# A vision tower kernel on one core: attention transposes two units behind the scores in place of three, value products three in place of four

## The chip, the cores and the metric

The kernel runs on one core of a Trainium2 chip. The metric is the device time of the whole program in microseconds. One launch does the whole tower: patch embedding, a 16-head attention block, a spectral feed-forward block, a gated convolution block and a mixture-of-experts block with 16 experts and two chosen per token. PE is TensorE, DVE is VectorE, ACT is ScalarE, POOL is GpSimd, SP is SyncE.

## The reference, cut to what matters

There are 16 images of 37 tokens each, 256 features, 16 heads of 16 features. The part that the change touches is the attention:

```python
q, k, v = (proj(Wq), proj(Wk), proj(Wv))        # (16 images, 16 heads, 37, 16)
q = q * cos + _rotate_half(q) * sin
k = k * cos + _rotate_half(k) * sin
scores = jnp.einsum('bhqd,bhkd->bhqk', q, k) * scale
scores = jnp.where(causal[None, None], -jnp.inf, scores)
attn = jax.nn.softmax(scores.astype(jnp.float32), axis=-1)
out = jnp.einsum('bhqk,bhkd->bhqd', attn, v)
out = out.transpose(0, 2, 1, 3).reshape(Bb, Ss, D)
return out @ Wo.T
...
h = h + _L0_attn_ref(_layernorm(h, axis=-1), ...)
h = h + _L0_ffn_ref(_layernorm(h, axis=-1), ...)
h = h + _L1_attn_ref(_layernorm(h, axis=-1), ...)
h = h + _L1_ffn_ref(_layernorm(h, axis=-1), ...)
```

## The kernel before

Each engine has one instruction stream, written out by hand. Nothing is scheduled by a planner: the order of the work on an engine is the order of the lines, and engines wait for one another on counting semaphores.

Activations are held with the features on the partitions and the 592 tokens along the row, in two halves of 296. The attention works on 16 **units** (`UNITS`). Unit u is a pair of images and one half of the heads (`m`, 8 heads). One unit runs through seven steps:

1. PE, **scores** (L668, L673): one product writes the causal mask into a bank, two products add the scores of the two images. They go to one of three `vbank` banks, so PE may be up to three units ahead of DVE.
2. DVE, **maximum** of each row and head (L1219), then the **subtraction** of it (L1222), which empties the bank.
3. ACT, **exponential** (L1061), into one of four buffers `pr[:, u % 4]`.
4. DVE, **sum** (L1234) and **reciprocal** (L1237). DVE does them for unit u-1 after the maximum and the subtraction of unit u.
5. POOL, **normalising multiply** (L469), which raises `probs_normal`.
6. PE, four **transposes** (L697) of the unit, behind a wait for `probs_normal`; then ACT **copies** them out of the bank (L1054).
7. PE, sixteen **value products** (L710, shown as x16 in the trace), behind a wait for that copy. Every second unit ACT copies two finished image pairs to `oT` (L1069).

PE goes through these in a loop over u. In one pass it issues the scores of unit u, then the transposes of unit u-3, then the value products of unit u-4. In pass 2 the products for the biases of later stages (L683 to L690, most with one output column) stand between. There are 20 passes: the last four issue no scores. In passes 16 to 19 the first steps of the next stage are mixed in: the output projection of the first half (`wo`) in pass 16, the mean for its layer norm in pass 17, the variance and the spectral products in pass 19. ACT has a loop of the same 20 passes: the copy of unit u-3, the exponential of unit u, in passes 0 to 5 some head splits of the keys (L1031), and the copy of `oT`. Its squares and its deviation (square root) for the layer norm follow in passes 18 and 19. DVE and POOL have loops over the units alone, and DVE's part of the layer norm between mean and square is the centring (L1153).

Of the kernel before, what the change touches and what calls it, by code (L numbers as in the profile page):

```python
# [60 lines left out]
UNITS = [(t, m) for t in range(DUOS) for m in range(DB)]  # L61
# [82 lines left out]
def vit_tower_kernel(nc, patches, spec_w, spec_c, tok_w, tok_add, tok_sel, attn_w, wo_w, consts, vecs,  # L144
# [3 lines left out]
    with ctx:  # L148
# [3 lines left out]
        def sem(name):  # L152
            return ctx.enter_context(nc.semaphore(name))
# [130 lines left out]
        def c(name, rows=P):  # L284
            at, n = CONST[name]
            return cst[0:rows, at:at + n]

        def vcol(name, m):
            at, _ = VEC[name]
            return vec[:, at + m:at + m + 1]  # L290
# [34 lines left out]
        pv_done = sem("pv_done")  # L325
# [203 lines left out]
        def _(pe):  # L529
            order = {"v": 0, "a": 0}  # L530

            def fill(key):

                if key in VNUM:
                    n = VNUM[key]
                    assert n == order["v"], (key, n, order)
                    order["v"] += 1
                    if n >= VBANKS:
                        pe.wait_ge(v_read, n - VBANKS + 1)
                    return vb(key)  # L540
                n = ANUM[key]
                assert n == order["a"], (key, n, order)
                order["a"] += 1
                if n >= ABANKS:
                    pe.wait_ge(a_read, n - ABANKS + 1)
                return ab(key)
# [13 lines left out]
            def mean(n, h, src, blocks):  # L560

                linear(("mean", n, h), fill(("mean", n, h))[:, 0:HALF], [means] * blocks,
                       [src[:, k, cols(h)] for k in range(blocks)])
# [7 lines left out]
            def read_out(*key):  # L571

                if key in VNUM:
                    pe.wait_ge(v_read, VNUM[key] + 1)
                else:
                    pe.wait_ge(a_read, ANUM[key] + 1)

            def dense(name, h, blocks, w, src, depth, first=0):

                for m in blocks:  # L580
                    linear((name, h, m), fill((name, h, m))[:, 0:HALF],
                           [w[:, k, first + m * P:first + (m + 1) * P] for k in range(depth)],
                           [src[:, k, cols(h)] for k in range(depth)])
# [74 lines left out]
                    mm.then_inc(a_full, 1)  # L658

            pe.wait_ge(bf16_consts, 2)  # L660
            for u in range(len(UNITS) + 4):
                if u < len(UNITS):
                    t, m = UNITS[u]
                    if t in (0, DUOS // 2):
                        pe.wait_ge(k_split, 2 * (2 * t // DUOS) + m + 1)
                        pe.wait_ge(q_ready, 2 * (2 * t // DUOS) + m + 1)
                    b = fill(("score", u))
                    nc.tensor.matmul(b[:, 0:nsc].rearrange("p (e n) -> p e n", e=HPB), maskb[:, :],  # L668
                                     identb[0:SEQ, 0:SEQ].unsqueeze(1).to_broadcast([SEQ, HPB, SEQ]),
                                     start=True, stop=False, skip_group_check=True)  # L670
                    for x in range(2):
                        c0 = (2 * t + x) * SEQ
                        mm = nc.tensor.matmul(b[KEYS * x:KEYS * x + SEQ, 0:nsc].rearrange("p (e n) -> p e n", e=HPB),  # L673
                                              qT[:, m, c0:c0 + SEQ], kheads[:, m, :, c0:c0 + SEQ],
                                              start=False, stop=True, skip_group_check=True)
                    mm.then_inc(v_full, 1)
                if u == 2:

                    pe.wait_ge(rest_in, 10 * 16)
                    b = fill(("biases",))  # L680
                    for m in range(DB):
                        for k in range(IB):
                            mm = nc.tensor.matmul(b[:, m:m + 1], fcw[:, k, m * P:(m + 1) * P], vcol("ln_b", k),  # L683
                                                  start=k == 0, stop=k == IB - 1)

                    for m in range(DB):
                        for k in range(IB):
                            nc.tensor.matmul(b[:, DB + EXPERTS + m:DB + EXPERTS + m + 1], outw[:, k, m * P:(m + 1) * P],
                                             vcol("cproj_b", k), start=k == 0, stop=k == IB - 1)
                    nc.tensor.matmul(b[:, DB:DB + EXPERTS], c("ones", 1), routerb[:, :], start=True, stop=True  # L690
                                     ).then_inc(v_full, 1)
                if 0 <= u - 3 < len(UNITS):
                    w = u - 3
                    b = fill(("pt", w))
                    pe.wait_ge(probs_normal, w + 1)
                    for a in range(HPB // 2):
                        mm = nc.tensor.transpose(b[:, a * P:(a + 1) * P],  # L697
                                                 pr[:, w % 4, 2 * a:2 * a + 2, :].rearrange("p e n -> p (e n)"), ident)
                    mm.then_inc(a_full, 1)
                if 0 <= u - 4 < len(UNITS):  # L700
                    w = u - 4
                    t, m = UNITS[w]
                    pe.wait_ge(a_read, ANUM["pt", w] + 1)
                    if m == 0 and t >= 2:
                        pe.wait_ge(o_ready, t - 1)

                    for x in range(2):
                        for a in range(HPB // 2):
                            at = 2 * HD * a
                            mm = nc.tensor.matmul(obank[t % 2][at:at + 2 * HD, (2 * m + x) * SEQ:(2 * m + x + 1) * SEQ],  # L710
                                                  vals[:, 2 * t + x, HPB // 2 * m + a, :], prT[:, w % 2, a, x, :],
                                                  start=True, stop=True, skip_group_check=True)
                    mm.then_inc(pv_done, 1)


                if u == len(UNITS):
                    pe.wait_ge(wo_in, 16)
                    dense("wo", 0, range(DB), wo, oT, DB)
                elif u == len(UNITS) + 1:
                    read_out("wo", 0, 1)  # L720
                    mean(1, 0, hT, DB)
                elif u == len(UNITS) + 3:
                    var(1, 0, DB)
                    dense("ffn", 0, range(DB), specm[:, :, :], cen, DB)

# [255 lines left out]
        def _(act):  # L981
# [54 lines left out]
            for m in range(DB):  # L1036
                split_keys(0, m, range(HPB))
                act.wait_ge(vals_zero, 1)
                for g in range(2 * m, 2 * m + 2):
# [4 lines left out]
                            vals[rows_of, VIMAGES * g:VIMAGES * (g + 1), :, x * HD:(x + 1) * HD],  # L1044
                            b[rows_of, :].rearrange("p (i a d) -> p i a d", i=VIMAGES, d=HD), ACT.Copy)
                    copied.then_inc(a_read, 1)
            for u in range(len(UNITS) + 4):
                if 0 <= u - 3 < len(UNITS):
                    w = u - 3
                    b = take(("pt", w))  # L1050
                    if w >= 2:
                        act.wait_ge(pv_done, w - 1)
                    turned_probs = b[:, :].rearrange("p (a i n) -> p a i n", a=HPB // 2, i=2)
                    nc.scalar.activation(prT[:, w % 2], turned_probs[:, :, :, 0:SEQ], ACT.Copy).then_inc(a_read, 1)  # L1054
                if u < len(UNITS):
                    act.wait_ge(v_read, VNUM["score", u] + 1)
                    if u == 0:
                        act.wait_ge(pads_zero, 1)
                    if u >= 4:
                        act.wait_ge(a_full, ANUM["pt", u - 4] + 1)  # L1060
                    nc.scalar.activation(pr[:, u % 4, :, 0:SEQ], sc[:, u % 2], ACT.Exp, scale=HD ** -0.5  # L1061
                                         ).then_inc(probs_ready, 1)
                if u < len(SPLITS):
                    for m, heads in SPLITS[u]:
                        split_keys(1, m, heads)
                if 0 <= u - 4 < len(UNITS) and UNITS[u - 4][1] == 1:
                    t = UNITS[u - 4][0]
                    act.wait_ge(pv_done, u - 3)
                    nc.scalar.activation(oT[:, :, 2 * t * SEQ:2 * (t + 1) * SEQ],  # L1069
                                         obank[t % 2][:, 0:4 * SEQ].rearrange("p (m n) -> p m n", m=2),  # L1070
                                         ACT.Copy).then_inc(o_ready, 1)
                if u == len(UNITS) + 2:
                    square(1, 0, DB)
                elif u == len(UNITS) + 3:
                    deviation(1, 0, DB)
            square(2, 0, DB)
            deviation(2, 0, DB)
# [511 lines left out]
```

## Time and profile before

| | before |
|---|---|
| median of 3 runs | 334.42 us (333.13 to 336.44) |
| the profiled execution's own time | 332.83 us |
| its span | 331.0 us |
| PE busy | 288.9 us, 87% of the span |
| DVE, ACT, POOL busy | 175.2, 114.4, 106.0 us |
| mean granted PE clock | 0.912 |

The profiled execution is 1.6 us faster than the median of the runs. Busy times are shares of the whole span, and the stages differ: the attention loop with its 16 units lies at about 59 to 98 us, the chain of dense products and norms follows until about 175 us, the routing until about 195 us, and the experts' loop after that. PE's busy time counts pipelined matmuls, whose ends are modelled.

### The profile page before, as it was taken

The numbers are of one execution on the slowest core, as the hardware profiler recorded it, in microseconds if no ns is written. First come the engines' busy times: TensorE is split into PE (matmuls) and PEld (weight loads), VectorE is DVE, ScalarE is ACT, GpSimd is POOL, SyncE is SP. The second block draws the span as 40 slices with busy tenths as digits, with TensorE's granted clock in tenths as the row PEclk, the third lists the DMA queues.
The fourth block names the chain that finished last, engine by engine and source line by source line (L and its number), as shares of the span: only waits on it lengthen the run. The fifth ranks groups of instructions, "written<-read, shape, count | busy, mean of one in ns | idle before, by whom it ended". The sixth has DMA issues, their size and how long they took to land.

```text
span 331.0 us, 9149 instructions
## 1 busy us (share of the span) xinstructions
PE 288.9 (87%) x3259; PEld 189.6 (57%) x3259; DVE 175.2 (53%) x437; ACT 114.4 (35%) x298; POOL 106.0 (32%) x117
## 2 busy tenths in 40 slices
PE   4999979999999999999999279999999999997400
PEld 3866668745566777777778155555555555554300
DVE  0200885668837746243513745666766666664440
ACT  1012247956551351154405203343344333333000
POOL 4000010424450002041000077777777770000550
PEclk9999999969999999999995558999999999999555
DMA  7992000000099930000283213998965898710240
GB/s 238 378 409 105 0 0 2 3 1 2 2 346 409 397 135 1 0 0 2 52 306 148 75 24 74 366 384 280 329 197 190 284 288 291 272 30 19 72 143 10
DMA packets 25596, 51.85 MB, mean 157 GB/s; under 512 B 9201, under 2 KB 14223, under 8 KB 25311
## 3 DMA queue, kind: packets, MB, share of 16 engines
q1 hardware_dynamic: 22974, 48.07, 40.6%
q0 software_dynamic: 2592, 3.38, 4.0%
q8 instruction: 20, 0.33, 0.4%
q14 instruction: 10, 0.07, 0.1%
HBM read 46.27 MB, written 5.18 MB: 155 GB/s over the span
## 4 chain that ended last, share of the span: by engine, by line
PE 76%; DVE 11%; issue 3%; POOL 3%; DMA 2%; ACT 2%; SPq 0%; DVEq 0%; ACTq 0%; POOLq 0%
PE bank L552 22%; PE bank L905 15%; PE bank L923 14%; PE bank L673 3%; DVE rstd L1160 3%; PE bank L595 3%; PE bank L697 3%; POOL mid L518 2%; PE bank L787 2%; PE bank L655 2%; PE bank L913 2%; PE bank L790 1%; PE bank L668 1%; PE bank L710 1%; PE bank L894 1%
## 5 line engine op out<-in xcount | busy, mean ns | idle before, releaser
L500 POOL DMA_INDIRECT front<-x_rows,source x66 | 63.7, 965 | 53.8 <-DVEq L1405 34.0
L905 PE MATMUL bank<-wexp,keym 128*32 128x256 f32 x592 | 41.0, 396 | 2.9 <-DVE bias L1439 1.1
L552 PE MATMUL bank<-flows,front 128*128 128x296 f32 x144 | 39.0, 417 | 2.4 <-DVE rot L1202 1.1
L923 PE MATMUL bank<-wexp,keym 128*32 128x256 f32 x592 | 40.5, 390 | 0.0
L1126 ACT ACTIVATE keym<-keym 128x256 f32<-128x256 f32 x52 | 21.7, 417 | 48.8 <-DVE keym L1451 43.9
L552 PEld LDWEIGHTS bank<-flows,front 128*128 128x128 f32 x144 | 26.8, 190 | 12.4 <-DVE rot L1202 1.6
L905 PEld LDWEIGHTS bank<-wexp,keym 128*32 128x32 f32 x592 | 17.4, 112 | 21.7 <-DVE keym L1448 8.0
L1425 DVE STREAM_TRANSPOSE keym<-keym 128x64 f32<-128x64 f32 x53 | 13.0, 245 | 30.9 <-PE bank L905 21.2
L1451 DVE TENSOR_TENSOR keym<-keym,bias 128x256 f32<-128x256 f32 x52 | 22.2, 426 | 7.4
L1431 DVE COPY keym<-bank 128x256 f32<-128x256 f32 x53 | 22.1, 418 | 2.2 <-PE bank L923 2.2
L518 POOL DMA_INDIRECT mid<-slot_rows,slot x10 | 9.4, 944 | 37.5 <-POOLq L514 34.8
L1448 DVE STREAM_TRANSPOSE keym<-bank 128x256 f32<-128x256 f32 x52 | 21.2, 407 | 0.0
L923 PEld LDWEIGHTS bank<-wexp,keym 128*32 128x32 f32 x592 | 16.9, 111 | 6.9 <-issue 0.5
L1160 DVE RECIPROCAL rstd<-std 128x296 f32<-128x296 f32 x8 | 16.0, 2000 | 8.2 <-ACT std L996 8.2
L913 PEld LDWEIGHTS bank<-keym,cst 128*32 128x32 f32 x424 | 11.5, 110 | 14.6 <-DVE keym L1431 12.1
L1107 ACT ACTIVATE flows<-bank 128x64 f32 x53 | 11.8, 223 | 20.8 <-PE bank L913 20.4
L1153 DVE SCALAR_TENSOR_TENSOR flows<-bank,flows 128x592 f32<-128x592 f32 x8 | 6.2, 775 | 22.6 <-PE bank L552 22.6
L913 PE MATMUL bank<-keym,cst 128*32 128x64 f32 x424 | 16.8, 227 | 1.2 <-DVE keym L1431 1.1
L1031 ACT ACTIVATE wexp<-kr,cst 128x296 f32<-128x296 f32 x32 | 14.6, 528 | 8.8 <-POOL kr L462 8.7
L469 POOL TENSOR_TENSOR mid<-mid,rden 128x296 f32<-128x296 f32 x16 | 11.0, 688 | 19.4 <-DVE rden L1237 19.4
L552 PE MATMUL bank<-front 128*128 128x296 f32 x64 | 16.9, 411 | 0.0
L1113 ACT ACTIVATE keym<-front 128x64 f32 (+1 forms) x54 | 13.0, 240 | 9.2 <-POOLq L496 9.2
(183 smaller groups left out, 462.1 us busy)
## 6 DMA issues: line engine op xcount, KB each, us to landing
wexp<-in_experts SPq DMA_DIRECT2D x12, 2048.0 KB, 13.6
front<-in_experts SPq DMA_DIRECT2D x2, 2048.0 KB
mid<-in_experts SPq DMA_DIRECT2D x2, 2048.0 KB, 8.3
slot_rows<-zerot SPq DMA_DIRECT2D x1, 2176.0 KB, 23.1
mid<-in_patches SPq DMA_DIRECT2D x2, 888.0 KB, 9.1
slot_rows<-flows SPq DMA_DIRECT2D x53, 32.0 KB
front<-x_rows,source POOLq DMA_INDIRECT x66, 4.0
front<-in_inproj_w SPq DMA_DIRECT2D x1, 1024.0 KB
```

The source lines that it names most:

```text
L500: nc.gpsimd.indirect_dma_start(out=xs[:, n, :], out_offset=None, in_=x_chunks, in_offset=bass.IndirectOffsetOnAxis(source[:, n:n + 1], 0)) ...
L518: nc.gpsimd.indirect_dma_start(out=g[0:ROWS[t], t, :], out_offset=None, in_=slot_rows, in_offset=bass.IndirectOffsetOnAxis(slot[0:ROWS[t], ...
L552: mm = nc.tensor.matmul(dst, l, r, start=k == 0, stop=k == len(pairs) - 1)
L905: mm = nc.tensor.matmul(up_bank[j * SUB:(j + 1) * SUB, 0:CH], xsT_now[:, k * SUB:(k + 1) * SUB], w1[:, k, j * CH:(j + 1) * CH], start=k == ...
L913: mm = nc.tensor.matmul(y_bank[j * SUB:(j + 1) * SUB, 0:DB * SUB], c("foldm"), ypart[:, j * DB * SUB:(j + 1) * DB * SUB], start=True, stop ...
L923: mm = nc.tensor.matmul(part_bank[j * SUB:(j + 1) * SUB, 0:D], hidT[:, m * SUB:(m + 1) * SUB], w2[:, m, :], start=x == 0, stop=x == HB // ...
L1031: kk = nc.scalar.activation(kheads[:, m, e, cols(h)], kr[:, m, :], ACT.Copy, scale=c("headmask")[:, e:e + 1])
L1126: nc.scalar.activation(hidT, biased, ACT.Relu).then_inc(hid_ready, 1)
L1160: then(nc.vector.reciprocal(rstd[:, h, :], std[:, h, :]))
L1431: nc.vector.tensor_copy(ypart, part_bank[:, 0:D]).then_inc(parts_ready, 1)
L1448: nc.vector.transpose(turned, up_bank[:, 0:CH]).then_inc(up_turned, 1)
L1451: nc.vector.tensor_tensor(biased.rearrange("p (m t) -> p m t", t=SUB), turned.rearrange("p (m t) -> p m t", t=SUB), bias[:, bass.ds(i, 1), ...
```

## The change

The lag of the transposes behind the scores goes from three units to two, the lag of the value products from four to three, on PE and on ACT alike. Both loops lose a pass (19 in place of 20). The variance, the spectral products and the deviation, which stood in the last pass, stand in the last but one of before. The loops of DVE and POOL, the buffers and the banks stay as they are.

```diff
-            for u in range(len(UNITS) + 4):
+            for u in range(len(UNITS) + 3):
                 if u < len(UNITS):
                     t, m = UNITS[u]
...
-                if 0 <= u - 3 < len(UNITS):
-                    w = u - 3
+                if 0 <= u - 2 < len(UNITS):
+                    w = u - 2
                     b = fill(("pt", w))
                     pe.wait_ge(probs_normal, w + 1)
...
-                if 0 <= u - 4 < len(UNITS):
-                    w = u - 4
+                if 0 <= u - 3 < len(UNITS):
+                    w = u - 3
                     t, m = UNITS[w]
                     pe.wait_ge(a_read, ANUM["pt", w] + 1)
...
-                elif u == len(UNITS) + 3:
+                if u == len(UNITS) + 2:
                     var(1, 0, DB)
                     dense("ffn", 0, range(DB), specm[:, :, :], cen, DB)
...
-            for u in range(len(UNITS) + 4):
-                if 0 <= u - 3 < len(UNITS):
-                    w = u - 3
+            for u in range(len(UNITS) + 3):
+                if 0 <= u - 2 < len(UNITS):
+                    w = u - 2
                     b = take(("pt", w))
...
-                if 0 <= u - 4 < len(UNITS) and UNITS[u - 4][1] == 1:
-                    t = UNITS[u - 4][0]
-                    act.wait_ge(pv_done, u - 3)
+                if 0 <= u - 3 < len(UNITS) and UNITS[u - 3][1] == 1:
+                    t = UNITS[u - 3][0]
+                    act.wait_ge(pv_done, u - 2)
...
                 if u == len(UNITS) + 2:
                     square(1, 0, DB)
-                elif u == len(UNITS) + 3:
                     deviation(1, 0, DB)
```

On PE at the start of the loop, behind the products for the biases (L688, L690); L668 and L673 are the scores of a unit, L697 the transposes, L710 the value products:

```order
 L688 MATMUL bank<-vec,outw 128x1 x8
 L690 MATMUL bank<-routerb,cst 128x16
-L668 MATMUL bank<-identb,maskb 128x296
-L673 MATMUL bank<-wexp,flows 37x296 x2
-L697 MATMUL bank<-cst,mid 128x128 x4
+L697 MATMUL bank<-cst,mid 128x128 x4
+L668 MATMUL bank<-identb,maskb 128x296
+L673 MATMUL bank<-wexp,flows 37x296 x2
+L697 MATMUL bank<-cst,mid 128x128 x4
+L710 MATMUL bank<-mid,wexp 32x37 x8
```

The transposes of unit 0 now stand ahead of the scores of unit 3, and the first value products ahead of the scores of unit 4, a pass earlier each.

On PE at the end of the loop; the first L552 rows are the mean of the layer norm, `keym` the variance, `specm` the spectral products:

```order
 L552 MATMUL bank<-flows,cst 128x296 x2
-L697 MATMUL bank<-cst,mid 128x128 x4
-L710 MATMUL bank<-mid,wexp 32x37 x16
+L710 MATMUL bank<-mid,wexp 32x37 x8
 L552 MATMUL bank<-keym,cst 128x296 x2
 L552 MATMUL bank<-flows,specm 128x296 x4
```

Between the mean and the variance stood the transposes of one unit and the value products of two; now the value products of one unit stand there.

On ACT early in the loop; L1061 is the exponential, L1031 the splitting of the keys, L1054 the copy of the transposed probabilities:

```order
 L1061 ACTIVATE mid<-mid 128x8x37
 L1031 ACTIVATE wexp<-kr,cst 128x296 x3
+L1054 ACTIVATE mid<-bank 128x296
 L1061 ACTIVATE mid<-mid 128x8x37
 L1031 ACTIVATE wexp<-kr,cst 128x296 x3
```

The copy of unit 0 now stands ahead of the exponential of unit 2, not of unit 3, and so it goes on for the units after it.

## Rows read from the trace of the kernel before

**Rows 1.** The page: the granted PE clock in 40 slices of 8.3 us.
```profile
PEclk9999999969999999999995558999999999999555
```

**Rows 2.** The chain that ended last: start, duration, engine, tile, line.
```profile
79.36 0.63 PE bank L673 x4
79.99 0.59 PE bank L697 x4
...
97.02 0.65 ACT keym L992
```

**Rows 3.** Timeline, one unit in the steady loop: start, duration, engine, line, operation [idle before].
```profile
79.06 0.30 PE L668 MATMUL bank<-identb,maskb 37*128 37x296 bf16 x1
...
79.29 0.70 PE L673 MATMUL bank<-wexp,flows 128*37 128x296 f32 x4
...
79.92 0.66 PE L697 MATMUL bank<-cst,mid 128*128 128x128 f32 x4
...
80.03 0.47 DVE L1219 TENSOR_REDUCE smax<-bank 128x8 f32<-128x296 f32 x1 [0.15 <-PE bank L673]
...
80.50 0.34 PE L710 MATMUL bank<-mid,wexp 128*32 128x37 f32 x16
...
80.61 0.42 ACT L1054 ACTIVATE mid<-bank 128x296 f32<-128x296 f32 x1 [0.84 <-PE bank L697]
...
80.78 0.30 PE L668 MATMUL bank<-identb,maskb 37*128 37x296 bf16 x1
80.92 0.45 DVE L1234 TENSOR_REDUCE psums<-mid 128x8 f32<-128x296 f32 x1
...
81.03 0.46 ACT L1061 ACTIVATE mid<-mid 128x296 f32<-128x296 f32 x1
...
81.40 0.20 DVE L1237 RECIPROCAL rden<-psums 128x8 f32<-128x8 f32 x1
...
81.64 0.66 PE L697 MATMUL bank<-cst,mid 128*128 128x128 f32 x4
81.68 0.69 POOL L469 TENSOR_TENSOR mid<-mid,rden 128x296 f32<-128x296 f32 x1 [1.03 <-DVE rden L1237]
```

**Rows 4.** Timeline, POOL's release of PE in a later stage.
```profile
142.20 1.44 POOL L486 TENSOR_TENSOR keym<-keym 128x592 f32<-128x592 f32 x1 [5.76 <-ACT keym L992]
...
143.69 1.26 PE L552 MATMUL bank<-keym,cst 128*128 128x296 f32 x4 [0.23 <-POOL keym L486]
```

**Rows 5.** Timeline, the first units after the products for the biases.
```profile
67.03 0.42 PE L668 MATMUL bank<-identb,maskb 37*128 37x296 bf16 x1
...
68.52 1.11 PE L697 MATMUL bank<-cst,mid 128*128 128x128 f32 x4
...
69.57 0.42 PE L668 MATMUL bank<-identb,maskb 37*128 37x296 bf16 x1
...
72.17 0.30 PE L668 MATMUL bank<-identb,maskb 37*128 37x296 bf16 x1
```

**Rows 6.** Timeline, the mean and the variance behind the loop.
```profile
94.86 1.26 PE L552 MATMUL bank<-flows,cst 128*128 128x296 f32 x4
...
96.17 0.78 DVE L1153 SCALAR_TENSOR_TENSOR flows<-bank,flows 128x592 f32<-128x592 f32 x1 [1.44 <-PE bank L552]
...
97.58 0.28 ACT L1069 ACTIVATE flows<-bank 128x148 f32<-128x148 f32 x1
...
97.82 1.24 PE L552 MATMUL bank<-keym,cst 128*128 128x296 f32 x4 [0.40 <-ACT keym L992]
97.87 1.28 ACT L996 ACT_TABLE_LOAD   x1
```

**Rows 7.** Windows: length, busy us (instructions) of PE, PEld, DVE, ACT, POOL, then PE clock, DMA.
```profile
41.00:42.00 1.00, 0.34 (x2) 0.00 (x0) 0.95 (x4) 0.00 (x0) 0.00 (x0) 1.00 0.00 0
...
65.00:66.00 1.00, 1.00 (x6) 1.00 (x6) 0.00 (x0) 1.00 (x4) 0.00 (x0) 0.50 0.00 0
...
71.00:72.00 1.00, 1.00 (x16) 0.77 (x18) 0.79 (x2) 0.29 (x2) 0.00 (x0) 0.70 0.00 0
```

## The prediction

> **What bounds the kernel now.** I read the chain of waits first. From 67 to 97 us it stays on PE: it alternates between the scores (L673) and the transposes (L697) of each unit, then leaves by way of the squares on ACT (L992) for the next stage [rows 2]. So PE sets the pace of the loop, and the length of the loop passes on to the end.
>
> The timeline of one steady unit shows the pace. Mask products start at 79.06 and again at 80.78, so a unit takes 1.72 us [rows 3]. Inside it, with T the start of a unit's mask product on PE: transposes at T + 0.86 (79.92), value products at T + 1.44 (80.50), the next unit at T + 1.72. From the transposes to the next unit PE needs 1.72 - 0.86 = 0.86 us. PE never waits in these units; there are 11 of them at this pace.
>
> The same rows give the way of a unit through the other engines. DVE takes the maximum at T + 0.97 (80.03), as soon as the scores end. After it, in order, come the subtraction, the sum and the reciprocal of the unit before, which ends at 81.40 + 0.20 = 81.60. POOL's multiply runs from 81.68 to 82.37, that is until **T + 3.31**. It is the multiply of unit u-1 if T belongs to unit u. DVE works nearly without pause: its turn from 80.03 to 81.60 is 1.57 us, and it waits 0.15 us for PE's next scores. So DVE cannot be much earlier than it is.
>
> **The change, part by part.** Call T(u) the start of unit u on PE.
>
> *1. The new wait on PE.* The multiply of unit u-1 ends at T(u) + 3.31. Before, the transposes of unit u-1 are issued in pass u+2. In the rows that is 79.06 + 1.72 + 1.72 + 0.86 = 83.36, some 0.99 us after POOL has ended (82.37). Now they are issued in pass u+1, at 81.64 if nothing waited, 0.73 us too early. PE gets them 0.05 us after POOL's end at the earliest: the one place where POOL is named as PE's releaser has POOL ending at 142.20 + 1.44 = 143.64 and PE starting at 143.69 [rows 4]. So the transposes start at T(u) + 3.36. The scores after next start 0.86 us later:
>
> T(u+2) = T(u) + 3.36 + 0.86 = T(u) + 4.22.
>
> Two units now take 4.22 us in place of 3.44, so one wait of 0.78 us per two units (one pass of 1.72, the next of 2.50, or any other division with the same sum). The pace is 2.11 us a unit. Before, the same loop ran over three units, 4.22 / 3 = 1.41 us each, and lay under PE's own 1.72.
>
> In pass 2 and pass 3 the transposes of units 0 and 1 find POOL ready (the biases take PE until 67.03, while the probabilities wait). In pass 4 the slow clock (below) hides it too. Passes 5, 7, 9, 11, 13 and 15 wait: 6 x 0.78 = **4.7 us**. Pass 16 has no scores, so its transposes (unit 14) would start at once; the multiply ends at T(15) + 3.31, and T(16) is T(15) + 2.50, so they wait 3.36 - 2.50 = **0.9 us** more. In pass 17 the output projection covers the wait.
>
> What is queued behind a waiting transpose on PE: the value products of unit u-3, ready long since, and the next scores. DVE waits for those, and nothing else is late by itself.
>
> *2. The first transposes and value products, a pass earlier.* They are not added work, since PE issues the same instructions in all. But they now stand ahead of the scores of unit 4, and what leaves in exchange stood between the mean and the variance: one set of transposes, one of value products. There PE waits anyway. The mean starts at 94.86, the centring on DVE at 96.17, the squares at 97.02, the variance at 97.82 [rows 2, 6]: 2.96 us, with 0.40 us of it idle on PE even now. That chain does not get shorter when PE has less to do in it. So the moved work costs its full length in front and gives nothing back behind. In front PE runs at half clock: the granted clock is 0.50 from about 65 us and rises within 71 to 72 us, after the products for the biases [rows 7]. At that clock a set of transposes takes 69.57 - 68.52 = 1.05 us [rows 5]. The value products I take at 0.35: 0.28 at full clock [rows 3], at most twice that. Together **1.4 us**. Against that, unit 4 took 72.17 - 69.57 = 2.60 us before, mostly at the slow clock, and begins 1.4 us later now, so most of it runs at the full one: about 2.2, **minus 0.4**.
>
> *3. ACT.* The copy of unit u-2 now stands ahead of the exponential of unit u, and it waits for the transposes. In a pass without a wait these start at T(u) + 0.86 and take 0.66, the copy 0.42 and the exponential 0.46 [rows 3], so the exponential ends near T(u) + 2.5. DVE takes the sum of unit u at T(u+1) + 0.97 + 0.89 (80.92 - 80.03), which is T(u) + 3.6. In a pass with the wait both ends are 0.78 us later. It fits with 1.1 us to spare and costs nothing. Where this cover is thin is in passes 3 to 5, in which ACT splits keys too: if they eat it, DVE's sum is late, then POOL, then the transposes (rival D).
>
> *4. The end.* In the last pass the square root's table load (97.87, 1.28 us) waited for the last copy to `oT` (97.58 to 97.86) [rows 6]. This copy now comes before the squares: **minus 0.1**. Queues: no DMA moves on SP or POOL; the loads of experts 1 to 3 hang on the last scores and those of expert 0 on the last value products, go with the loop, and are needed 90 us later.
>
> Sum: 4.7 + 0.9 + 1.4 - 0.4 - 0.1 = **+6.5 us**. Bounds of the unknowns: the release of PE by POOL at 0 to 0.15 us instead of 0.05 (seven times, -0.3 to +0.7), the moved work at 1.3 to 1.6. So 6.1 to 7.4 without clock effects.
>
> *The clock.* PE will be idle for 0.78 us in 4.22. The trace shows PE much emptier without a fall: from 41 to 42 us it is busy 0.34 us of 1.00, and the clock is 1.00 [rows 7]. So I leave the clock of the loop as it is, and the sum at +6.5. A rule speaks against it: the Trainium skill, TensorE: Matmul & The Clock Gate, section "A second HAM failure mode: psum-queue depth-cycling", says that frequent small idle times between groups of matmuls let the clock swing between its two levels, and in "Part 4: PE-mode transpose" that transposes do not count as busy in the same way. By that rule the sum would be between +11 and +16.
>
> **Against the times.** 332.83 + 6.5 = 339.3 on the scale of the profiled execution. It lies 1.6 us under the median shown, and I forecast a median: 334.42 + 6.5 = **340.9 us**.
>
> **The rivals.**
>
> *A, the forecast, 0.77.* PE waits for POOL in the loop.
>
> *B, no wait, hence no slowdown that can be told, 0.09.* The mechanism: each unit's multiply is done when PE comes to the transposes. Then only part 2 and the end are left, 1.4 - 0.4 - 0.1 = +0.9, **335.3 us**. For it: the loop has four buffers and three banks, and the scores still go ahead of the wait. Against it: the multiply is 0.73 us late, DVE has 0.15 us of idle per unit to give, and nothing on the way from scores to multiply is removed. It decides if the way T to T + 3.31 shrinks to 2.53 or less; each 0.1 us less takes 0.7 us off the sum.
>
> *C, the clock falls in the loop, 0.10.* For it: the fall at 65 us came with PE busy 1.00, in the products with a single column [rows 7]; a loop with a wait has less work per time than now. Against it: 41 to 42 us. Price: at the half clock a unit without value products took 69.57 - 67.03 = 2.54 us [rows 5], with them 2.9. If half of the 12 units after unit 4 ran so, 6 x (2.9 - 2.11) = 4.7 more; if all, 9.5: **345.6 to 350.4 us**.
>
> *D, ACT turns late as well, 0.04.* In passes 3 to 5 ACT has a copy, an exponential, up to three key splits and now and then a copy to `oT` to do: 0.42 + 0.46 + 1.4 + 0.28 = 2.6 us in a pass of 2.1 to 2.5. Its delay may reach 3 x 0.5 = 1.5 us. If the 1.1 us are used up before (a late copy holds the exponential behind it), up to 1.5 us come on top once: **342.4 us**. That the change does nothing at all is ruled out by the order on PE, which has the transposes a pass earlier.
>
> **The numbers.** The likeliest time is A's 340.9. Its own spread is the bounds above, the 1.6 us between the profiled execution and the median, and up to 1.5 us from where in the later slices the clock of 0.5 begins and ends once all is shifted [rows 1]: 337.6 to 344.5. That holds D and nearly all of A, about 8 in 10, and leaves out B and C. Changes under 1% (3.3 us) are what a measurement of this kernel can hardly tell from none. Slower by over 1% (above 337.8): nearly all of A, C and D, 0.88. Within 1%: B and the low edge of A, 0.10. Faster: 0.02, B with a shorter stretch at half clock.
>
> **What would show it.** In the profile of the changed kernel: idle time of PE before L697 with POOL's `mid` (L469) as releaser, some 5.5 us over about seven waits of 0.7 to 0.9; a unit at 2.1 us on average; DVE's idle before the maximum risen by 0.4 us a unit; the distance from mean to variance still near 3.0 us; more idle on PE in it; the granted clock 1.00 in the loop after 72 us. Wrong would make it: waits on PE that name ACT, a clock of 0.50 in the loop, or POOL's multiply ending less than 2.6 us after T.

## The result and the profile after

The changed kernel takes 341.66 us (median, 341.0 to 344.84), against 333.77 us before (332.91 to 336.44, the runs shown ahead and one more). The ratio is 1.0252, with a 95% interval of 1.0203 to 1.0302: 7.9 us slower. A second measurement on another chip gave 341.23 against 333.0 us, 1.0234 (1.0195 to 1.0273). The forecast was 340.9 us.

The page of the changed kernel, its PE line and its granted clock (compare [rows 1]):

```profile
PE 290.1 (86%) x3259; PEld 189.6 (56%) x3259; DVE 175.1 (52%) x437; ACT 114.3 (34%) x298; POOL 106.4 (31%) x117
...
PEclk9999999769999999999997756999999999999555
```

Each engine's busy time is that of before within 1.3 us, while the span grew by 8.2. So most of the time went into waiting. Who PE waited for from 58 to 108 us (total us, times, longest), first in the kernel before:

```profile
PE bank L552 <- DVE flows L1250: 0.8, 1, 0.8
PE bank L552 <- ACT keym L992: 0.4, 1, 0.4
PE bank L710 <- ACT mid L1054: 0.2, 1, 0.2
```

and then in the changed one:

```profile
PE bank L697 <- POOL mid L469: 5.6, 7, 0.8
PE bank L552 <- ACT keym L992: 1.4, 1, 1.4
```

The wait of the transposes for POOL was absent before, and that of the variance for ACT was 0.4 us. (The wait for `flows` comes later than 108 us in the changed kernel.) The chain that ended last shows it in order of time. Before, it alternated between scores and transposes on PE alone [rows 2]. Now it goes by way of POOL once in every two units:

```profile
84.16 0.63 PE bank L697 x4
...
85.29 0.65 PE bank L673 x4
...
87.62 0.70 POOL mid L469
88.45 0.63 PE bank L697 x4
...
97.95 0.70 POOL mid L469
98.79 0.63 PE bank L697 x4
99.69 2.19 PE bank L552 x8
```

Between 85.94 (end of the scores at L673) and 87.62 lie the maximum, the subtraction, the sum and the reciprocal on DVE (the sum and reciprocal being those of the unit before). The timeline of such a pair of units (compare [rows 3], which is one unit of 1.72 us):

```profile
80.70 0.30 PE L668 MATMUL bank<-identb,maskb 37*128 37x296 bf16 x1
...
81.67 0.47 DVE L1218 TENSOR_REDUCE smax<-bank 128x8 f32<-128x296 f32 x1 [0.98 <-PE bank L673]
...
82.44 0.30 PE L668 MATMUL bank<-identb,maskb 37*128 37x296 bf16 x1
...
83.04 0.20 DVE L1236 RECIPROCAL rden<-psums 128x8 f32<-128x8 f32 x1
83.33 0.69 POOL L469 TENSOR_TENSOR mid<-mid,rden 128x296 f32<-128x296 f32 x1 [1.87 <-DVE rden L1236]
...
84.16 0.63 PE L697 MATMUL bank<-cst,mid 128*128 128x128 f32 x4 [0.79 <-POOL mid L469]
...
84.72 0.34 PE L710 MATMUL bank<-mid,wexp 128*32 128x37 f32 x16
...
84.99 0.30 PE L668 MATMUL bank<-identb,maskb 37*128 37x296 bf16 x1
```

Units start at 80.70, 82.44 and 84.99. The pair takes 4.29 us in place of 3.44. The multiply ends at 83.33 + 0.69 = 84.02 and PE starts 0.14 us later; the value products (L710), whose inputs were copied before this wait began, stand behind it.

A second profile of each kernel allows a comparison in which the slow clock around the first units is equally long: 3.4 us in both, against 6.8 us before and 10.2 us after in the first pair. (These lengths are added up from the granted clock of windows of 1 us; the expectations below have 3, 6.4 and 10.1 us for the same stretches.) Distances in us, by the starts of PE's rows:

| stretch | before, 2nd | changed, 2nd | more | before, 1st | changed, 1st | more |
|---|---|---|---|---|---|---|
| first scores to unit 5 | 11.19 | 12.37 | 1.2 | 12.71 | 15.08 | 2.4 |
| unit 5 to the transposes of pass 16 | 18.95 | 24.93 | 6.0 | 18.95 | 24.94 | 6.0 |
| these to the mean | 3.74 | 5.31 | 1.6 | 3.74 | 3.73 | 0.0 |
| mean to the end of the span | 236.8 | 236.0 | -0.8 | 236.1 | 236.7 | 0.6 |

The loss lies between the first scores and the mean of the layer norm. What follows differs by 0.6 us one way and 0.8 the other, so it shows no loss.

### The profile page after: what moved, and what is told of

It reads as the page before. It is cut to its first block, busy times and chain, and to the rows that moved or that the text cites. A ratio compares the mean times of both kernels' runs of the same rounds, so it can differ in the third digit from the quotient of the medians.

```text
span 339.2 us, 9149 instructions
## 1 busy us (share of the span) xinstructions
PE 290.1 (86%) x3259; PEld 189.6 (56%) x3259; DVE 175.1 (52%) x437; ACT 114.3 (34%) x298; POOL 106.4 (31%) x117
## 4 chain that ended last, share of the span: by engine, by line
PE 72%; DVE 13%; issue 4%; POOL 4%; DMA 3%; ACT 1%; SPq 0%; DVEq 0%; ACTq 0%; POOLq 0%
PE bank L552 22%; PE bank L905 15%; PE bank L923 14%; DVE rstd L1159 3%; PE bank L673 2%; PE bank L787 2%; POOL mid L518 2%; PE bank L655 2%; PE bank L913 2%; PE bank L697 2%; PE bank L595 2%; DMA mid<-in_spec_c 1%; POOL mid L469 1%; PE bank L790 1%; PE bank L894 1%
## 5 line engine op out<-in xcount | busy, mean ns | idle before, releaser
L905 PE MATMUL bank<-wexp,keym 128*32 128x256 f32 x592 | 41.6, 400 | 3.2 <-DVE bias L1438 1.1
L552 PE MATMUL bank<-flows,front 128*128 128x296 f32 x144 | 39.0, 417 | 2.3 <-DVE rot L1201 1.1
L923 PE MATMUL bank<-wexp,keym 128*32 128x256 f32 x592 | 40.8, 390 | 0.0
L552 PEld LDWEIGHTS bank<-flows,front 128*128 128x128 f32 x144 | 26.8, 190 | 12.4 <-DVE rot L1201 1.6
L518 POOL DMA_INDIRECT mid<-slot_rows,slot x10 | 9.4, 942 | 38.2 <-POOLq L514 35.4
L1031 ACT ACTIVATE wexp<-kr,cst 128x296 f32<-128x296 f32 x32 | 14.6, 527 | 8.8 <-POOL kr L462 8.7
L552 PE MATMUL bank<-front 128*128 128x296 f32 x64 | 16.9, 411 | 0.0
```

The lines of the kernel that those rows point to most:

```text
L518: nc.gpsimd.indirect_dma_start(out=g[0:ROWS[t], t, :], out_offset=None, in_=slot_rows, in_offset=bass.IndirectOffsetOnAxis(slot[0:ROWS[t], ...
L552: mm = nc.tensor.matmul(dst, l, r, start=k == 0, stop=k == len(pairs) - 1)
L905: mm = nc.tensor.matmul(up_bank[j * SUB:(j + 1) * SUB, 0:CH], xsT_now[:, k * SUB:(k + 1) * SUB], w1[:, k, j * CH:(j + 1) * CH], start=k == ...
L923: mm = nc.tensor.matmul(part_bank[j * SUB:(j + 1) * SUB, 0:D], hidT[:, m * SUB:(m + 1) * SUB], w2[:, m, :], start=x == 0, stop=x == HB // ...
L1031: kk = nc.scalar.activation(kheads[:, m, e, cols(h)], kr[:, m, :], ACT.Copy, scale=c("headmask")[:, e:e + 1])
```

## The experiments

**1. The way through DVE and POOL made shorter, in both kernels.** Sum, reciprocal and multiply are done for one head of eight; the other probabilities stay unnormalised. Both kernels then give the same data, so their whole times can be compared.

```diff
-                p8 = pr[:, u % 4, :, 0:SEQ]
+                p8 = pr[:, u % 4, 0:1, 0:SEQ]
...
-                    then(nc.vector.tensor_reduce(psums[:, w % 2, :], pr[:, w % 4, :, 0:SEQ], AX.X, ALU.add))
+                    then(nc.vector.tensor_reduce(psums[:, w % 2, 0:1], pr[:, w % 4, 0:1, 0:SEQ], AX.X, ALU.add))
```

The kernel before with this:

> The kernel before, with DVE's sum and reciprocal and POOL's multiply done for one head of eight: the probabilities of the other seven heads stay unnormalised, so later data and the number of expert tiles differ, and the whole time can only be compared with the other kernels that leave out the same. It is the control. All theories: PE sets the pace at 1.72 us a unit, no wait of L697 for POOL, and the distance from the first scores after the products for the biases to the mean (L552) stays 27.8 us.

The changed kernel with this:

> The changed kernel with the same part left out (sum, reciprocal and multiply for one head of eight). Theory: the whole loss comes from the multiply ending 0.8 us too late, and from the transposes moved ahead of unit 4. With the way through DVE and POOL shorter by about 0.9 us the waits of L697 for POOL go from 5.6 us to under 0.3, the pace is 1.72 us a unit, and the distance from the end of the products for the biases to the mean is 29.1 us (27.8 + 1.2 of moved work), so it stays 1.1 us slower than before_short. Rival (the lag itself costs, by the order on PE or ACT): 2.1 us a unit as now, distance 35 us, 7 us slower than before_short. Rival (the earlier transposes give their time back at the end of the loop): equal to before_short within 0.3 us.

Measured: 333.17 us (ratio to the kernel before 0.9996, 0.9961 to 1.0030) and 335.56 us (1.0089, 1.0046 to 1.0132), 2.4 us apart (1.1 expected) in place of 7.9. The changed kernel's waits on PE from 62 to 108 us:

```profile
PE bank L552 <- ACT keym L992: 1.4, 1, 1.4
PE bank L697 <- POOL mid L469: 0.8, 1, 0.8
PE bank L552 <- DVE flows L1249: 0.7, 1, 0.7
```

Six of the seven listed waits are gone, and units start 1.72 and 1.82 us apart in turn, 3.54 us a pair in place of 4.29. The 0.1 us over PE's own 3.44 is still POOL's release, too short for the list:

```profile
83.79 0.24 POOL L469 TENSOR_TENSOR mid<-mid,rden 128x37 f32<-128x37 f32 x1 [1.58 <-DVE rden L1236]
...
84.18 0.63 PE L697 MATMUL bank<-cst,mid 128*128 128x128 f32 x4
```

The multiply ends at 84.03 and the transposes start 0.15 us later, 2.70 us after their unit's mask product (81.48): the way lost 0.76 us (3.46 before this edit), and the pair 0.75. So the order on PE and on ACT costs nothing that these rows show beyond the moved work; the late multiply costs. One long wait stayed, against the expectation of under 0.3 us: that of pass 16, 0.82 us. Its transposes follow the last value products with no scores between, so they come 0.86 us sooner than in any other pass. From the scores of unit 15 to these transposes it is 2.71 us, against 1.74 in the control, 1.0 us more; five pairs add 0.5, and the moved work about 1.2 (below). That is 2.7 us for the 2.4 measured. The rival that the earlier transposes give their time back at the end of the loop is out. The control's own distance from the biases to the mean was 28.6 us, not 27.8, with a slow clock of 10.2 us in place of 6.8.

**2. POOL's multiply alone made shorter.** The first line of that edit only; output as in the two kernels above.

> The changed kernel with POOL's multiply alone cut to one head of eight (sums and reciprocals whole). Output data as in before_short. If the multiply then takes 0.2 us in place of 0.69, theory: a pair of units takes 4.29 - 0.49 = 3.80 us, each of seven waits of L697 falls from 0.79 to 0.30, their sum from 5.6 to 2.2, and the distance from the products for the biases to the mean is 35.0 - 3.4 = 31.6 us. Rival (PE waits for something else that hides behind POOL, DVE's turn for instance): waits of 0.6 us or more are left, with DVE as releaser.

Measured: the multiply takes 0.24 us, 0.45 less; 338.71 us (2 runs, ratio to the kernel before 1.0176, 1.0103 to 1.0248). A waiting transpose in the loop:

```profile
79.99 0.24 POOL L469 TENSOR_TENSOR mid<-mid,rden 128x37 f32<-128x37 f32 x1 [1.78 <-DVE rden L1236]
...
80.38 0.63 PE L697 MATMUL bank<-cst,mid 128*128 128x128 f32 x4 [0.26 <-POOL mid L469]
...
81.21 0.30 PE L668 MATMUL bank<-identb,maskb 37*128 37x296 bf16 x1
```

A pair of units takes 3.85 us (4.29 - 0.45 = 3.84), the waits 2.4 us in six (expected 2.2): five of 0.26 and, in pass 16, one of 1.11, longer than before since pass 15 no longer waits. POOL remains the releaser at every one. So each 0.1 us by which the multiply comes sooner takes 0.1 us off a pair. The distance from the biases to the mean fell to 32.7 us instead of 31.6. From unit 5 to the transposes of pass 16 it fell by 2.7 us (24.94 to 22.27), which is six times 0.44, not seven times 0.49: the rest of the shortfall lies in the first units, with more of the slow clock behind the biases.

**3. The value products put ahead of the transposes in each pass of PE.** All work is kept.

```diff
                 if 0 <= u - 3 < len(UNITS):
                     w = u - 3
                     ...
                     mm.then_inc(pv_done, 1)
                 if 0 <= u - 2 < len(UNITS):
                     w = u - 2
                     b = fill(("pt", w))
```

> The changed kernel with the value products of unit u-3 put ahead of the transposes of unit u-2 in each pass of PE. All work is kept. Theory: what stands behind the waiting transposes is ready long since, so 0.28 us of work moves into each wait: waits of 0.51 in place of 0.79, a pair of units 4.01 in place of 4.29, 35.0 - 7 x 0.28 = 33.1 us from the products for the biases to the mean, 339.7 us in all (2.0 under the changed kernel, 6 over the kernel before). Rival (DVE or ACT already sets the pace of 2.15 us a unit): no change, 341.7.

Measured: 339.35 us (339.7 expected), ratio to before 1.0190 (1.0139 to 1.0240). That is 2.3 us under the changed kernel's 341.66, or 1.7 us if each is taken against the kernel before that ran beside it (6.2 and 7.9 over). A pair takes 4.03 us (4.01 expected). PE waits 2.9 us for POOL (seven times, 0.4 at most) in place of 5.6, and once 0.5 us for ACT's copy, in pass 16. So DVE and ACT did not set the pace of 2.15 us: the work queued behind the wait did its part.

**4. The transposes alone at the shorter lag.** The value products stay four units behind, with 20 passes on PE and on ACT. Against the changed kernel, on PE:

```diff
-                if 0 <= u - 3 < len(UNITS):
-                    w = u - 3
+                if 0 <= u - 4 < len(UNITS):
+                    w = u - 4
                     t, m = UNITS[w]
                     pe.wait_ge(a_read, ANUM["pt", w] + 1)
```

> Half of the change: the transposes and their copies at a lag of two units, the value products at four as before, 20 passes. Theory: the same seven waits for POOL, 5.6 us in all, since only the transposes wait for it; one set of value products less ahead of unit 4 (0.4 us), so 341.2 us, 0.4 under the changed kernel. Rival (the value products' lag, by way of ACT's copies, is what slows the loop): most of the 7.9 us gone, 335 us or less.

Measured: 341.46 us, ratio 1.0249 (1.0175 to 1.0322), waits for POOL 5.7 us in six: five of 0.8 and one of 1.67 in pass 16. The loss comes with the transposes' lag alone; that of the value products shows no price. The expected 0.4 us against the changed kernel is too little for these runs to show.

**5. The second half of the products for the biases moved to 39 us, in both kernels.** This was to price the slow clock that stood in the sum.

```diff
+                    if h == 0 and m == 0:
+                        pe.wait_ge(rest_in, 10 * 16)
+                        late = obank[1]
+                        for n in range(DB):
+                            for k in range(IB):
+                                nc.tensor.matmul(late[:, 256 + n:257 + n], outw[:, k, n * P:(n + 1) * P],
+                                                 vcol("cproj_b", k), start=k == 0, stop=k == IB - 1)
+                        nc.tensor.matmul(late[:, 264:264 + EXPERTS], c("ones", 1), routerb[:, :], start=True, stop=True)
...
-                    for m in range(DB):
-                        for k in range(IB):
-                            nc.tensor.matmul(b[:, DB + EXPERTS + m:DB + EXPERTS + m + 1], outw[:, k, m * P:(m + 1) * P],
-                                             vcol("cproj_b", k), start=k == 0, stop=k == IB - 1)
```

With the lags of before:

> The kernel before, lags of three and four, with the second half of the products for the biases (L688, L690: 17 products, some 3.1 us at 62 to 67 us) issued between the first query and key products, at about 41 us, where PE waits 1.1 and 0.7 us for DVE; their results go to a free bank. All work is kept. It prices the slow clock that stood in my sum. Theory: the fall to half clock at 65 us comes from the long row of products with one column; with half of it gone it does not come. Saved: 3.1 us of products, 0.4 to 1.2 us for each of units 3 and 4 at full clock, lost about 0.5 to 1.0 at 41 to 45 us: some 4.5 us, 329.5 us. Rival (the clock falls all the same): 2 us or less saved, 332 us.

With the changed lags:

> The changed kernel with the same move of the products for the biases. Theory: at full clock the moved transposes and value products cost 0.86 in place of 1.45 us, but pass 4 is no longer hidden by the slow clock, and waits fall in passes 4 to 16: 5.6 to 6.4 us in sum. So 7 us stay between it and before_early: 336.7 us. Rival (the loss in the loop hangs on the slow clock before it): under 5 us between the two.

Measured: 330.18 us (0.9922, 0.9889 to 0.9955; 329.5 expected) and 338.22 us (1.0176, 1.0114 to 1.0238; 336.7 expected), 8.0 us apart. PE waits 5.1 us for POOL in the second (5.6 to 6.4 expected). The first beats both kernels: **3.0 us under the kernel before**. But the theory behind it failed: the clock fell all the same, from 66.2 to 69.6 us in the first profile and from 64.4 to 74.7 in the second. In the first it fell at 42.3 to 45.7 us as well, 1 us behind the products that were moved there; in the second it did not. What the rows show of the gain is the row of products itself (2.2 us at full clock, 3.2 in the profile with the longer slow stretch), which now lies where PE waited 1.1 and 0.7 us for DVE before: from 36 to 60 us PE waits for DVE no more, and the first scores start 0.6 to 1.0 us later than in the two profiles of the kernel before.

```profile
39.21 1.84 PE L647 MATMUL bank<-vec,outw 128*128 128x1 f32 x16
40.98 0.39 PE L649 MATMUL bank<-routerb,cst 1*128 1x16 f32 x2
41.30 3.36 PE L552 MATMUL bank<-flows,front 128*128 128x296 f32 x8
44.45 4.25 PE L552 MATMUL bank<-outw,front 128*128 128x256 f32 x16
```

**6. All products for the biases moved there, in both kernels.** The first half (`fcw` with `ln_b`) follows at m == 1, also into the free bank, and the job in pass 2 is gone. POOL's work behind the loop waits for the scores of unit 3 instead of the biases.

```diff
+                    if h == 0 and m == 1:
+                        for n in range(DB):
+                            for k in range(IB):
+                                nc.tensor.matmul(late[:, 258 + n:259 + n], fcw[:, k, n * P:(n + 1) * P],
+                                                 vcol("ln_b", k), start=k == 0, stop=k == IB - 1)
```

> Lags of three and four, all products for the biases issued at 39 to 45 us among the query and key products. All work is kept. Clock theory: with no long row of products of one column and width one ahead of the loop, the clock stays at 1.00 through it. PE then waits for POOL's first multiply (about 64.1 us) for 0.6 us, and units 3 to 5 run at full clock: 1.9 us later at 45 us than before_early, 4.4 us gained from there to unit 5, so 2.5 us under it, 327.7 us. Rival (the clock falls in the score and transpose work itself): a stretch at 0.50 is there again, 330 to 332 us.

With the changed lags:

> The changed kernel with the same move of all products for the biases: the cost of the lag without the slow clock in front. Theory: a wait at each second pass from the first transposes on, 0.43 us a unit over about 13 units, 0.9 in the last pass and 0.86 of moved work: 7.3 us more than before_early_all, waits for POOL of 6 to 8 us in sum, 335.0 us. Rival (a loop with waits at the start lets the clock fall by itself): a stretch at 0.50 here and none in before_early_all, and a distance of 10 us.

Measured: 331.06 us (0.9940, 0.9899 to 0.9981) and 338.27 us (1.0135, 1.0092 to 1.0177), 7.2 us apart (7.3 expected), with waits for POOL of 8.3 us in the changed one. Each is 3.3 us over what was expected of it (327.7 and 335.0). The slow clock went along with the products: from 42.7 to 53.0 us in the first profile and from 41.8 to 45.2 in the second. Windows of the first of the two (length, then busy us of PE, PEld, DVE, ACT, POOL, the granted clock, DMA):

```profile
42.00:44.00 2.00, 2.00 (x7) 1.37 (x6) 1.73 (x5) 0.00 (x0) 0.41 (x1) 0.68 0.00 0
44.00:46.00 2.00, 2.00 (x11) 1.84 (x9) 1.91 (x5) 1.51 (x4) 0.40 (x1) 0.50 0.00 0
...
52.00:54.00 2.00, 2.00 (x9) 1.39 (x9) 0.01 (x1) 0.00 (x0) 0.00 (x0) 0.76 0.00 0
```

In the loop of this kernel the clock is 1.00 throughout, and in the changed one with the same move it is 1.00 from 45.2 us to the end of the loop. So the early fall comes with the products with one column and not with the scores and transposes. Moving the first half of them too gains nothing over experiment 5: PE now waits 1.4 us for POOL and 1.0 us for ACT in the first units, and the profiled execution (333.99 us) had 10.2 us of slow clock.

**7. Both kernels once more, unchanged.**

The changed kernel:

> The changed kernel unchanged, for its time and a second profile beside the kernel before on one chip. In the first pair of profiles the slow clock lasted 6.4 us before and 10.1 us after. If the length of that stretch is chance, as the other profiles suggest (2.7 to 10.1 us in kernels of either lag), the median stays 7 to 8 us over the kernel before, and the loss inside the loop from unit 5 on is 5.1 us plus 0.9 in pass 16 again. If the change lengthens it, this profile shows 10 us once more.

The kernel before:

> The kernel before unchanged, for a second profile. In its first profile, from the first scores to the mean of the layer norm takes 35.4 us with a slow-clock stretch of 6.4 us; in before_short 36.9 us with 9.8 us. Theory: PE sets the pace of this loop, so each microsecond at half clock costs about half of one (0.45), and none of it depends on the lag: 33.9 us with a stretch of 3 us, 35.4 with 6.4, 36.9 with 9.8. The changed kernel took 43.75 us with 10.1 and 42.6 with 3.1, only 0.16 per microsecond, since a faster PE waits longer for POOL. Rival (the length of the stretch is not what moves these figures): 35.4 again whatever the stretch. The time ratio to the kernel before is 1.000 within 0.5%.

Measured: 341.23 us against 333.0, and 333.21 against 333.3 us (1.0006, 0.9983 to 1.0029). The slow stretch was 3.4 us long in both. First scores to mean took 33.88 us in the kernel before, as expected, and unit 5 to pass 16 took 6.0 us more in the changed one, in two divisions of nearly the same sum: 7 waits of 0.8 in the first profile, 13 of 0.3 to 1.1 in the second:

```profile
PE bank L697 <- POOL mid L469: 5.8, 13, 1.1
```

The first of these 13 is in pass 4 (0.28 us), which the longer slow clock of the first profile had covered.

The 0.16 us per microsecond of slow clock that I had put down for the changed kernel was wrong, because its second profile holds another fall, at the end of the loop. Without the 1.6 us of that fall (below) it comes to 0.4, as in the kernel before. Its windows:

```profile
95.00:96.00 1.00, 0.25 (x16) 0.13 (x16) 0.62 (x3) 0.77 (x2) 0.45 (x1) 1.00 0.74 147
96.00:97.00 1.00, 0.62 (x4) 0.54 (x4) 0.47 (x2) 0.00 (x0) 0.65 (x2) 0.79 0.94 315
97.00:98.00 1.00, 1.00 (x19) 0.70 (x18) 0.00 (x0) 0.65 (x2) 1.00 (x2) 0.50 1.02 418
```

The wait of pass 16 is the longest (1.14 us here), and PE is busy 0.25 us of the microsecond from 95 to 96. From about 96.6 to 100 us the clock is 0.50, 1.2 GHz; the output projection takes 3.41 us for 2.26. This costs 5.31 - 3.73 = 1.6 us. Of the eight profiles with the transposes two units behind (the changed kernel, its repetition and experiments 1 to 6), three have this fall; of the five with three units, none. The three are those with the longest waits in pass 16: 1.14, 1.46 and 1.67 us, against 1.11 or less in the other five. The wait is long there when pass 15 had a short one or none: in all three the waits of the two passes together are 1.6 to 1.7 us, as in the changed kernel's first profile, where they are 0.79 and 0.84. But a wait alone does not do it. The changed kernel of experiment 6 waits 2.08 us before its first transposes, and the clock stays at 1.00:

```profile
65.00:66.00 1.00, 0.00 (x0) 0.00 (x0) 0.91 (x3) 1.00 (x4) 0.59 (x2) 1.00 0.00 0
66.00:67.00 1.00, 0.33 (x3) 0.36 (x4) 0.97 (x6) 1.00 (x4) 0.52 (x1) 1.00 0.00 0
```

## Why the prediction was right, and where it was not

The forecast was 340.9 us (+6.5); the measured medians are 7.9 and 8.2 us over their kernels before. The time itself came closer (0.8 us off) than the change did (1.4 us), and that is luck: the forecast added its +6.5 to a median of 334.42, and the kernel before has 333.77 with its fourth run.

- **What bounds the loop**: right. PE's own 1.72 us a unit before; the way through DVE and POOL after. Experiments 1 and 2 show it, by two sizes of the shortening (0.76 and 0.45 us in the way, 0.75 and 0.44 in the pair).
- **The new wait** (step 1): the mechanism right, the term too small. The loop was put at 4.22 us a pair and is 4.29, since POOL releases PE 0.14 us after its end here, not 0.05 as in the one row of before [rows 4]. The bound of 0.15 had it. (The rest of the pass takes 0.83 us, not 0.86.) A pair is thus 0.85 us longer than before (4.29 - 3.44), not 0.78, though the wait that the profile lists is 0.79. In pass 16 it is 0.84 for 0.9. From unit 5 to pass 16 the sum had 4.7 + 0.9 = 5.6 us and the profiles 6.0. That pass 4 would be covered by the slow clock held only where this was long.
- **The moved work** (step 2): 1.4 - 0.4 = +1.0 forecast. In the first pair of profiles the transposes take 1.04 us and the value products 0.41, and unit 4 gives back 0.22 us (2.60 to 2.38), not 0.4: +1.2. The +2.4 of the table's first pair holds 1.15 us more, by which the products for the biases took longer (4.99 to 6.14 us), the clock having fallen 1.5 us after their start and not 2.7. In the pair with equally long slow clocks the stretch is +1.2, the 0.3 us wait of pass 4 included. Mean to variance is 2.95 us (105.47 - 102.52) in place of 2.96, as said, with 1.4 us of it idle on PE.
- **ACT** (step 3): in the changed kernel no wait of PE in the loop names it; exponentials end before DVE wants them, but for the last one, for which DVE waits 0.63 us without delay to PE. Experiment 3 shows that no other engine sets the pace.
- **The end** (step 4): mean to deviation 4.23 us (106.75 - 102.52) in place of 4.31, the 0.1 us.
- **The clock**: the step that failed in part. I left it out of the sum. Within the loop it stays at 1.00, as the row at 41 us spoke for, against the rule that the prediction quoted from the Trainium skill, TensorE: Matmul & The Clock Gate. But in three of eight profiles it falls at the end of the loop, where rival C had not looked, for 1.6 us. It comes with the longest waits of pass 16, but a longer wait elsewhere brought none (experiment 7), and no run of its own changes that wait alone: the cause of this fall stays open. Whether transposes count as busy, the other half of the rule, no run here tells apart.

So the loss is 6.0 + 1.2 - 0.1 = 7.1 us from the loop and its ends. The second fall adds about 0.6 on average, which is an estimate (three in eight of 1.6, over profiles of seven different kernels; of the changed kernel's own two profiles one has it). That is 7.7 against 7.9 and 8.2 measured; the rest is within the intervals.

Rival B (no wait) fell with the first row of waits. Experiment 1, with 2.4 us, is near to what it priced (0.9) only once the 1.0 us of pass 16 and the 0.5 us left in the pairs are added. D was not seen.

## What to carry to other kernels

A lag between steps of a software pipeline is slack against the way through the other engines. Take from the trace when the last producer ends, relative to the start of its unit, and compare that with the place where the consumer now stands: 3.31 us against 2.58 us told the outcome, and 3.31 + the release + the rest of the pass, divided by the number of units in the loop, gives the pace. Less lag gains nothing where the drain at the end is held by another chain; and when a step must wait, put the work that is ready ahead of it (about 2 us back here).

## What the runs showed of the hardware that was not expected

- In all thirteen profiles the clock of TensorE fell to half during a row of fp32 products with a single output column or up to 1.7 us behind it, with PE busy in nearly all of the time between (0.83 to 1.00 of each microsecond). The fall moved along when the row was moved from 62 to 39 us. Half a row of 16 or 17 such products was enough in three of the four profiles that had it at 39 us, and not in the fourth (the second of experiment 5). How long the clock stayed low varied between profiles of one kernel: 6.8 and 3.4 us before, 10.2 and 3.4 us after.
- In the kernel whose pace PE sets, this length passes on to the time: 33.9, 35.4 and 36.9 us from the first scores to the mean for 3.4, 6.8 and 10.2 us of slow clock, the last in the control of experiment 1.
- The same kind of release, POOL to PE, took 0.05 us after a 1.44 us multiply in one place, 0.14 us after a 0.69 us one in another, and 0.15 us there after a multiply of 0.24 us.
